# Row maxima of two heads by one reduction over two neighbouring score banks

### What does this kernel compute?

```python
scores = jnp.einsum('bhqd,bhkd->bhqk', q, k) / SCALE
causal_mask = jnp.arange(seq)[None, :] > jnp.arange(seq)[:, None]
scores = jnp.where(causal_mask, jnp.float32(-1000000000000.0), scores)
probs = jax.nn.softmax(scores, axis=-1)   # needs the maximum of each row
```

### What was edited?

The five units of a pair come in another order: the two of block 3 first, then the two of blocks 2 and 0, then block 1. Where the first of such two lies in bank 0, its partner lies in bank 1, and VectorE waits for both, reduces both heads by one instruction (two for blocks 2 and 0) over a view of the two banks, and frees both. As five units are an odd number, this holds in every second pair of heads; in the others each bank is reduced by itself. Block 1 of a pair is always reduced by one instruction over its one bank. A section has 44 reductions in place of 64.

```diff
+MAX_UNITS = (0, 2, 1, 3, 4)
@@ TensorE
-                        pair_, u = divmod(i, 5)
+                        pair_, u = i // 5, MAX_UNITS[i % 5]
@@ VectorE
-                def largest(src, h, q, at_=0):
-
-                    return V.tensor_reduce(nmax[:, h, q:q + 1], src[:, at_:at_ + (q + 1) * P], AX.X, ALU.max,
-                                           negate=True)
+                def largest(src, h, q):
+
+                    to = nmax[:, h, q:q + 1] if len(src.shape) == 2 else nmax[:, h:h + 2, q]
+                    return V.tensor_reduce(to, src, AX.X, ALU.max, negate=True)
@@
-                        pair_, u = divmod(i, 5)
-                        src = took()
-                        if u == 4:
-                            largest(src, 2 * pair_, 1)
-                            last = largest(src, 2 * pair_ + 1, 1, 2 * P)
-                        elif u % 2 == 0:
-                            last = largest(src, 2 * pair_ + u // 2, 3)
+                        h, unit = i // 5 * 2, i % 5
+                        if unit == 4:
+                            last = largest(took().rearrange("p (h k) -> p h k", h=2), h, 1)
+                            last.then_inc(g_taken.sem, 1)
+                        elif unit % 2 == 0:
+                            bank_, beside = g[0] % NG, g[0] % NG < NG - 1
+                            if not beside:
+                                h += unit % 2
+                                src = took()
+                                last = largest(src[:, 0:S if unit == 0 else 3 * P], h, 3 if unit == 0 else 2)
+                                if unit == 2:
+                                    last = largest(src[:, 3 * P:], h, 0)
+                                last.then_inc(g_taken.sem, 1)
                         else:
-                            largest(src, 2 * pair_ + u // 2, 2)
-                            last = largest(src, 2 * pair_ + u // 2, 0, 3 * P)
-                        last.then_inc(g_taken.sem, 1)
+                            if beside:
+                                took(0), took(2)
+                                src = psum[:, bank_:bank_ + 2, :]
+                            else:
+                                h, src = h + 1, took()
+                            cut = lambda lo, hi: src[:, :, lo:hi] if beside else src[:, lo:hi]
+                            last = largest(cut(0, S if unit == 1 else 3 * P), h, 3 if unit == 1 else 2)
+                            if unit == 3:
+                                last = largest(cut(3 * P, S), h, 0)
+                            last.then_inc(g_taken.sem, 2 if beside else 1)
```

More of the change, by code:

```diff
@@ L1225, in _ @@
                         dve.wait_ge(slots_ready.sem, slots_ready.of(sec.x, 1))
-                    assert name[0] in "cl" or name == "sc_k" or (g[0], heard[0]) == (
+                    assert name[0] in "cl" or name in ("sc_k", "x_scores", "x_sums", "s_max") or (g[0], heard[0]) == (
                         TOOK[sec.kind][name, i], PRODUCED[sec.kind][name, i]), (name, i, g, heard)
```

### Where does the old version spend its time?

How to read it: one execution, slowest core, us unless ns; L and a number is a source line. 1 busy time by engine, 2 the same in 40 slices (tenths; PEclk the granted TensorE clock), 3 DMA queues, 4 the chain that set the end, 5 groups by cost and what they waited for, 6 DMA issues and landing times. The chain is left out here.

```text
span 2127.9 us, 33083 instructions
## 1 busy us (share of the span) xinstructions
PE 1844.0 (87%) x11503; PEld 1011.5 (48%) x11503; DVE 1139.5 (54%) x2408; ACT 778.8 (37%) x1210; POOL 385.4 (18%) x404
## 2 busy tenths in 40 slices
PE   3778889888988998899889988989899929999995
PEld 2335336433643364345434533453355326776864
DVE  6626864685568556855684667467744621201101
ACT  1033453345244534453445344534443703122030
POOL 1004001400240033003300230033005010312303
PEclk8689999999999999999999999999999969999997
DMA  7507001700170017002600250034000013522414
GB/s 251 59 12 114 10 2 42 122 1 2 43 122 1 2 42 123 2 1 80 85 2 21 85 60 2 21 85 48 2 11 8 1 41 113 120 82 62 103 43 106
DMA packets 101566, 113.46 MB, mean 53 GB/s; under 512 B 9216, under 2 KB 96097, under 8 KB 101256
## 3 DMA queue, kind: packets, MB, share of 16 engines
q1 hardware_dynamic: 87360, 89.17, 20.5%
q0 software_dynamic: 9984, 12.77, 3.4%
q10 hardware_dynamic: 4048, 9.29, 1.2%
HBM read 75.04 MB, written 42.53 MB: 55 GB/s over the span
## 5 line engine op out<-in xcount | busy, mean ns | idle before, releaser
L610 ACT ACTIVATE pr_x<-psum,key_bias,k_inv 128x512 f32<-128x512 f32 x416 | 299.9, 773 | 293.4 <-PE psum L875 292.4
L1152 DVE TENSOR_TENSOR xn_x<-xn_x,pr_x 128x1024 f32<-128x1024 f32 x240 | 292.3, 1218 | 52.9 <-ACT pr_x L610 51.1
L875 PE MATMUL psum<-qT,xk 64*64 64x512 f32 x2176 | 300.5, 622 | 2.5 <-DVE sumT_x L1157 1.6
L887 PE MATMUL psum<-pr_x,xv 64*64 64x512 f32 x2176 | 290.3, 603 | 0.0
L1027 DVE TENSOR_REDUCE nmax<-psum 128x1 f32<-128x512 f32 (+3 forms) x512 | 222.4, 484 | 69.4 <-PE psum L736 67.6
L594 ACT ACTIVATE pr_s<-psum 128x512 f32<-128x512 f32 x320 | 174.2, 608 | 168.1 <-PE psum L736 99.3
L488 POOL TENSOR_TENSOR inv_r<-var_r,minus_half 128x4 f32<-128x4 f32 x8 | 8.1, 1008 | 886.0 <-DVE var_r L1002 886.0
L1367 PE MATMUL psum<-w,hT 128*128 128x256 f32 x768 | 166.4, 379 | 0.0
L1355 PE MATMUL psum<-xeT,w 128*128 128x384 f32 x512 | 165.8, 486 | 0.0
L1413 DVE TENSOR_TENSOR oe<-psum,b 128x512 f32<-128x512 f32 x24 | 16.6, 692 | 274.1 <-PE psum L1367 274.1
L1315 ACT ACTIVATE hT<-psum,b 128x384 f32<-128x384 f32 x128 | 74.3, 580 | 236.0 <-PE psum L1355 236.0
(11 more groups left out here) (226 smaller groups left out, 2466.4 us busy)
## 6 DMA issues: line engine op xcount, KB each, us to landing
w<-in_L_ffn_w SPq DMA_DIRECT2D x16, 1024.0 KB, 9.7
parts<-pr_s SPq DMA_DIRECT2D x48, 256.0 KB, 2.4
q_stack<-parts SPq DMA_DIRECT2D x48, 256.0 KB, 8.9
k_stack<-parts SPq DMA_DIRECT2D x48, 256.0 KB, 19.8
cb<-in_ctx SPq DMA_DIRECT2D x8, 1152.0 KB
xe<-expert_in SPq DMA_DIRECT2D x8, 792.0 KB, 6.4
expert_in<-xn_x ACTq DMA_DIRECT2D x12, 512.0 KB, 7.9
xn_s<-in_x SPq DMA_DIRECT2D x8, 512.0 KB, 3.8
```

Source lines behind the costliest of these rows:

```text
L610: nc.scalar.activation(pr_x[:, (2 * i + hh) % NPX, :], SX(k - 2 + hh), ACT.Exp, bias=bias, scale=k_inv[:, j * XH + h:j * XH + h + 1]).then ...
L875: mm(dst[to:to + XD, :], xk[lo:lo + XD, hp, j * P + to:j * P + to + XD], qT[lo:lo + XD, hp, :], start=True, stop=True, tile_position=(lo, to),
L887: mm(SUMS[rt][to:to + XD, :], xv[lo:lo + XD, j, 2 * hp + hh, :], pr_x[lo:lo + XD, (2 * i + hh) % NPX, :], start=j == 0, stop=j == KT - 1, ...
L1152: V.tensor_tensor(added, both_heads(i - 1) if j == 1 else added, both_heads(i), ALU.add).then_inc(tiles_added.sem, 1)
```

### What were the times without the change?

| what | before |
|---|---|
| median of three runs (lowest to highest) | 2131.72 us (2130.88 to 2140.65) |
| profiled execution: its time, its span | 2129.69 us, 2127.9 us |
| TensorE (PE) busy | 1844.0 us, 87% |
| VectorE (DVE) busy | 1139.5 us, 54% |
| ScalarE (ACT) busy | 778.8 us, 37% |
| the reductions `largest` (L1027) | 512 of them, 222.4 us busy, mean 484 ns |
| TensorE idle ahead of `seen` (L723) | 42.2 us, 27.0 us of it ended by the row maxima |

### What was expected?

It took TensorE to set the pace in the seven turns, VectorE close behind, and both to be nearly full in FIRST. Sum: 2131.7 + 6 - 2, about 2136 us, between 2122 and 2146.

### Faster or slower?

New time over old: 1.0045, so close to no change.

| what | before | after |
|---|---|---|
| median of 20 runs each, same chips (lowest to highest) | 2133.85 us (2121.35 to 2141.16) | 2142.43 us (2124.97 to 2153.1) |
| ratio, 95% interval | | 1.0045 (1.0026 to 1.0063) |
| profiled execution: its time, its span | 2129.69 us, 2127.9 us | 2143.11 us, 2141.4 us |
| VectorE busy | 1139.5 us | 1126.9 us |
| row-maximum reductions | 512, 222.4 us busy | 352, 210.9 us busy |

The kernel became slower by about 0.45%, though VectorE has 160 instructions and 12.6 us of work less.

A forecast was written before the change was run, and what follows sets the result against it.

The forecast's parts named there:

- 6 us lost in the first section: FIRST, where no cross-attention fills the gap: 7 us lost in four joint pairs, less 1 us for fewer instructions.
- 2 us won in the turns: Seven turns: the gain entered in the sum as 2 us, from an estimated 0 to 3 us.
- the units of the joint pairs are filled and then read one after the other: FIRST: in four joint pairs, 16 of 40 units lose overlap of filling and reading, 7 us in all.
- 1.9 us for each of four such pairs: FIRST: estimated time lost in each joint pair, written as 7 us in all.
- less 1 us in all for fewer instructions: FIRST: 1 us won back because VectorE runs fewer instructions.
- 1.7 us forecast: VectorE time freed in a section by 20 fewer instructions, some 0.08 us each; 13 us in all.
- 0 to 3 us: Seven turns: total gain expected, from two pairs taking 12.45 us against 12.5.
- TensorE sets the pace there: Seven turns: only TensorE's 0.57 us stall in a pair can be won, at most 32 us over 56 pairs.
- the joint wait puts off the reading of that bank: Turns, joint pairs: VectorE idles some 0.45 us until the second bank is filled, so block 1 is reduced later.
- the 0.8 and 0.4 us that were laid out: Turns: TensorE's expected stall, 0.8 us after a jointly reduced pair and 0.4 us after the other.
- forecast 12.45: Turns: expected time in us for two pairs of heads, against 12.5 before.
- The strongest way to the other side: Turns: freed VectorE time removes most of the stall, about 25 us, giving 2113 us; any faster result had chance 0.14.

### Why was the prediction right?

The forecast was 2136 us, between 2122 and 2146, most likely within 0.5% of before and by its sum a little slower: 6 us lost in the first section, 2 us won in the turns. Measured: 2142.43 us against 2133.85, ratio 1.0045 (1.0026 to 1.0063). Place and direction of the loss were right. Its size was not: 10.4 us were lost in the first section and no gain was seen in the turns. That the time still came out within 0.5% was narrow, and the interval reaches beyond.

**The main cause.** In the first section nothing but the row maxima runs, on two PSUM banks. The change makes VectorE wait until both are filled, read both by one instruction and free both together, so in every second pair of heads (a joint pair) TensorE and VectorE no longer work at the same time. The stretch from its first reduction to the cast of its maxima grew from 31.4 to 41.8 us, by 10.4 us, and 8.6 us separate the two medians. With each bank reduced by itself in that section alone, the stretch was 31.9 us and the kernel as fast as before (ratio 0.9975, 0.9944 to 1.0005). With joint reductions in that section alone, the stretch was 41.7 us. With joint reductions kept and four banks in turn in that section, it was 24.7 us and the kernel faster than before (ratio 0.9961, 0.9935 to 0.9987); TensorE's granted clock was then 0.93 and not 0.51, which is taken apart below.

**Where the prediction named the loss, and what it mis-sized.** It said that in the first section the units of the joint pairs are filled and then read one after the other. That was so. It took 1.9 us for each of four such pairs, less 1 us in all for fewer instructions, 6 us net (four times 1.9 is 7.6, not the 7 it wrote); it was 10.4 us. It gives no working for the 1.9 us, so what it left out is not on record. The runs show what makes the size. VectorE waits three times for a joint pair: 0.91 us ahead of the first joint reduction, 1.62 us ahead of the second, and 0.91 us ahead of the unit that closes the pair, whose bank can't be filled before both are free. With 0.21 us more it idled 3.65 us in a cycle of two pairs, where it had idled 2 x 0.25 us before: 3.15 us more. Less 0.6 us of instruction time, two pairs cost 2.5 us more, and there are four such cycles. This is at a granted clock of 0.50, where nearly the whole stretch ran. With the clock held at 1.00 by matmuls of no use, the three waits were 0.64, 1.00 and 0.60 us and two pairs cost 1.94 us more (8.68 against 2 x 3.37 us). So the forecast, 1.5 us net for each such pair, is nearer to what the upper clock gives; its sum had no term for the clock.

**Clock or overlap?** The granted clock of the stretch fell from 0.60 to 0.51, so the lower clock was a rival. With TensorE's gaps filled by matmuls of no use the clock was 1.00 throughout; the stretch then took 34.5 us with the change and 27.4 us without, one run each, still 7.1 us apart. So lost overlap makes most of the loss without any difference of clock. The other 3.3 us (10.4 - 7.1) go with the clock in two ways. Every fill that nothing overlaps is longer: the matmuls of a bank with 384 and 128 scores and its mask took 0.61 and 0.42 us at 0.50, 0.39 and 0.27 us at 1.00; in four cycles that is 4 x (2.51 - 1.94) = 2.3 us. And the kernel before ran the first 7 us of its stretch at 1.00, the changed one only the first 1 us. At a clock of 1.00 and 0.93, 34.5 us on two banks stand against 24.7 us on four, so the gain of the four banks is not the clock's either. The Trainium skill, "TensorE: Matmul & The Clock Gate", Part 1, has the clock pass half of the pulses until activity releases it; the two levels agree with the 0.50 and 1.00 of the windows here. That activity releases it fits the run with added matmuls; it is not seen in the kernel before, whose stretch stayed at 0.50 from 90 us on though TensorE's rows show it busy for 3.68 of every 4 us.

**The gain that was not seen in the turns.** In the seven turns the change spares VectorE about 1.6 us each, 1.7 us forecast (132.5 us busy in a turn before, 130.9 after: 20 instructions less, 0.08 us each, though the fixed part of one instruction's duration is about 0.145 us). Nothing of it is seen: 1400.4 us over all seven before and after. The forecast was 0 to 3 us, on the ground that TensorE sets the pace there and is held up once a pair, until the bank of query block 1 (the last unit of a pair) is free, and that the joint wait puts off the reading of that bank. That stall was 0.57 us; it is 0.53 us behind a joint pair and 0.51 us behind the other, not the 0.8 and 0.4 us that were laid out. Two pairs take 12.41 us, before 12.5, forecast 12.45: the sum is near, the two stalls that it was laid out from are not, so that is in part luck. The reason itself held, at a smaller size. With no joint banks in the turns the stall was 0.51 us in every pair; with the joint wait, but an instruction and a release for each bank, it was 0.66 us behind a joint pair; with the wide instructions it is 0.53 us. So the joint wait adds about 0.15 us and the wide instructions, with their joint release, give about 0.13 us back. What is left of the gain, 0.57 to 0.51 us, comes with the new order and the one instruction for block 1.

The 0.09 us in 28 such cycles are 2.5 us. That is less than the scatter: the seven turns took 1395.2 to 1402.3 us in the four profiled executions whose turns run as the change has them, 1395.3 and 1400.4 us in two whose turns run as before. Equal turns differ by 4 us and more as TensorE's granted clock drops to 0.50 for a few us at a time, once in a turn of 204.5 us before and three times in one of 208.8 us; what makes it drop stays open.

**The strongest way to the other side** was that VectorE's freed time removes most of the stall, for 2113 us. It did not: 0.53 and 0.51 of 0.57 us are left, as the joint wait takes back what the wide instructions free.

**What the joint instruction itself did.** It was not slow: 1226 ns over two banks against 2 x 686. With an instruction and a release for each bank, and the joint wait kept, the stretch was 36.9 us: 4.9 of the 10.4 us come from freeing both late, and 5.5 from waiting for both (at the lower clock alone 1.1 and 1.4 us in a cycle of two pairs). The Trainium skill, "Perfetto Trace Analysis", Matmuls, advises to let matmul groups rotate through different PSUM banks, so that reading one overlaps filling the next; the stretches of 41.8 us on two banks and 24.7 us on four (at granted clocks of 0.51 and 0.93) agree with that advice.

### What carries over to other kernels?

An instruction that spans two buffers of a ring of two turns double buffering into single buffering: count the buffers that are left to fill while it reads, before counting the fixed cost it saves. The same instruction cost next to nothing where the producer has other work (a stall of 0.53 us against 0.51 in the interleaved turns), and lost no overlap where the ring is as deep as two of its reads (four banks: VectorE busy for 24.28 of 24.70 us). So look first at the stretch in which the producer has nothing else to do.

### What did the runs show of the hardware that was not expected?

The granted clock of one and the same short stretch depended on the kernel. With four banks it stayed at 1.00 from 84 to 100 us of the span, with TensorE busy by its rows for 2.64 to 3.10 of every 4 us. With two banks and no filler matmuls it fell to 0.50, within 1 to 7 us of the first reduction, and stayed there to the end of the stretch, even before the change, when TensorE's rows show it busy for 3.68 of every 4 us. With filler matmuls the kernel before needed 27.4 us in place of 31.4 for that stretch. Why the clock fell in one and not in the other is not shown.

The time of the whole kernel goes with the granted clock from run to run: of 31 runs of the kernel before, the fastest (2120.84 us) had a mean of 0.960 and the slowest (2142.92 us) one of 0.946.
